# First Wo slices, two more Wo row places and the context loaded in another order; spare groups of FFN tile 0 one in three

## The edit

Rows 0 and 1 of Wo are loaded after the V transpose of tile 14 and ahead of the probabilities of that tile, instead of after the K transposes of tile 15. Two more row places lie in the space of the second context buffer (`ctx_b`), so that rows 2 and 3 have their own; these rows and the first context chunk are loaded ahead of the K transposes of tile 15. Rows 4 to 7 follow in the last pass, and the second context chunk waits until row 3 has been turned, since it overwrites its place. Each Wo row has its own semaphore. In FFN tile 0 the eight spare units move from two neighbouring pairs for each matrix to every third unit, and the second buffer `spare_b` is used for groups 5 and above instead of group 5 alone.

```diff
--- before.py
+++ after.py
@@ -133,6 +133,11 @@
         wo_rows, ctx_a, wo_t, ctx_b = carve(((2, H), F32), ((CT * TG, 2, KT, GROUPS), F16),
                                             ((2, KT, H), F16), ((CT * TG, 2, KT, GROUPS), F16))
         ctx_t = (ctx_a, ctx_b)
+        more_rows = ctx_b.rearrange("p a b k g -> p (a b k g)").bitcast(F32).rearrange("p (n h) -> p n h", h=H)
+
+        def wo_place(n):
+
+            return wo_rows[:, n % 2, :] if n % 4 < 2 or n >= 4 else more_rows[:, n % 2, :]
 
         q_raw, q_16, gu_t, down_t, g_acc, u_acc, h_sb, h_parts, down_tmp = carve(
             ((3, H), I32), ((3, H), F16), ((2, KT, P), F16), ((2, KT, P), F16), ((2, HALF), F32),
@@ -190,7 +195,7 @@
         ctx_stored = sem("ctx_stored")
         scales_loaded = sem("scales_loaded")
         xt_loaded = sem("xt_loaded")
-        wo_loaded = [sem(f"wo_loaded{k}") for k in range(2)]
+        wo_loaded = [sem(f"wo_loaded{k}") for k in range(KT)]
         wo_turned = sem("wo_turned")
         wo_hi = sem("wo_hi")
         wo_lo = sem("wo_lo")
@@ -438,7 +443,7 @@
             before = (0, 32)[t] if isinstance(t, int) and t < 2 else 36 * t - 6
             return before + sum(in_use(t, n) for n in range(slot + 1))
 
-        SPARE = ((4, 5, 10, 11, 20, 21, 26, 27), (8, 9))
+        SPARE = ((4, 7, 10, 13, 20, 23, 26, 29), (8, 9))
 
         def by_spare(t, kind, unit):
 
@@ -618,7 +623,7 @@
             def turn_wo(n2):
 
                 n, half = n2 // 2, n2 % 2
-                pe.wait_ge(wo_loaded[n % 2], 16 * (n // 2 + 1))
+                pe.wait_ge(wo_loaded[n], 16)
                 if n2 == 0:
 
                     pe.wait_ge(batch_out[1], TT * 3)
@@ -631,7 +636,7 @@
                     pe.wait_ge(wo_lo, n2 - 1)
                 for k in range(4):
                     last = turn(wo_bank(n2)[:, k * P:(k + 1) * P],
-                                wo_rows[:, n % 2, (4 * half + k) * P:(4 * half + k + 1) * P], ident32[:])
+                                wo_place(n)[:, (4 * half + k) * P:(4 * half + k + 1) * P], ident32[:])
                 last.then_inc(wo_turned, 1)
 
             def output_unit(n, ks):
@@ -963,7 +968,7 @@
 
                 mat, g, half = idx // 16, idx // 2 % 8, idx % 2
                 act.wait_ge(gu_done, units_made(t, GU_SLOT[idx]))
-                if g == 5:
+                if t == 0 and g >= 5:
                     dst = spare_b
                     if mat == UP:
                         act.wait_ge(spare_sum, half + 1)
@@ -1496,9 +1501,11 @@
                     .then_inc(ctx_loaded[c % 2], 16)
 
             def load_wo(n):
-                if n >= 2:
+                if n in (4, 5):
+                    sp.wait_ge(wo_turned, 2 * (n - 3))
+                elif n > 5:
                     sp.wait_ge(wo_turned, 2 * (n - 1))
-                sp.dma_start(wo_rows[:, n % 2, :], Wo[n * P:(n + 1) * P, :]).then_inc(wo_loaded[n % 2], 16)
+                sp.dma_start(wo_place(n), Wo[n * P:(n + 1) * P, :]).then_inc(wo_loaded[n], 16)
 
             def tile_2(i):
                 if not isinstance(i, int) or i + 1 < TT:
@@ -1506,32 +1513,35 @@
                 if not isinstance(i, int) or i > 1:
                     store_context(i - 2)
                 store_v(i - 1)
-                if not projects(i):
-                    load_wo(2)
                 turn_v(i - 1)
+                if ends(i):
+
+                    sp.wait_ge(unit_done, 6 * (TT - 1) + 2)
+                    load_wo(0)
+                    load_wo(1)
                 if not isinstance(i, int) or i + 1 < TT:
                     turn_x(i + 1)
                 if not projects(i):
-                    for n in range(3, KT):
+                    for n in range(4, KT):
                         load_wo(n)
                 for q in range(4):
                     turn_probs(i - 1, q)
                 if not isinstance(i, int) or i + 1 < TT:
                     store_xt(i + 1)
+                if ends(i):
+                    sp.wait_ge(ctx_stored, 64 * 2 * CT)
+                    load_context(0)
+
+                    sp.wait_ge(unit_done, 6 * (TT - 1) + 4)
+                    load_wo(2)
+                    load_wo(3)
                 if projects(i):
                     turn_k(i)
                 if not projects(i):
 
                     sp.wait_ge(unit_done, 6 * TT)
+                    sp.wait_ge(wo_turned, 8)
                     load_context(1)
-                if isinstance(i, int) and i == TT - 1:
-
-
-                    sp.wait_ge(unit_done, 6 * (TT - 1) + 2)
-                    load_wo(0)
-                    load_wo(1)
-                    sp.wait_ge(ctx_stored, 64 * 2 * CT)
-                    load_context(0)
 
             def first_tile():
                 store_xt(0)
```

## The program it belongs to

```python
xn = _layernorm(x)                                   # x: (4, 512, 1024)
q, k, v = (xn @ W.T + b for W, b in ((Wq, bq), (Wk, bk), (Wv, bv)))   # to (B, S, 32 heads, 32)
scores = einsum('bshd,bsgd->bshg', q, k) / sqrt(32)
attn = softmax(where(scores > 0.001, scores, -inf))
ctx = einsum('bshg,bsgd->bshd', attn, v)
y = x + (ctx @ Wo.T + bo)
# group-scaled int4 weights, group 128: gate, up are 3584 x 1024, down is 1024 x 3584
y = y + (silu(xn @ Wg.T) * (xn @ Wu.T)) @ Wd.T
```

## Where the time went without the edit

| what | value |
|---|---|
| time, median of 3 (us) | 2017.5 |
| the profiled execution's own time (us) | 2018.38 |
| its span in the trace (us) | 2016.6 |
| mean granted TensorE clock | 0.996 |
| TensorE busy | 98% of the span |
| VectorE, ScalarE, GpSimd busy | 80%, 59%, 68% |
| TensorE in the chain that ended last | 88% |
| TensorE busy, 600 to 650 us | 44.89 of 50 us, granted clock 0.97 |
| granted clock, 631 to 633 us | 0.50 |
| DMA busy share, 615 to 618 us | 0.94 |
| TensorE busy, 800 to 860 us | 17.51 + 16.04 + 18.35 of 60 us |
| TensorE busy, 900 to 920 us | 19.93 of 20 us |

### One profiled run, no edit

One profiled execution on the slowest core, in us unless ns is written; L12 is line 12 of the kernel. 1 busy time (PEld: TensorE's weight loads), 2 busy tenths in 40 slices (PEclk: granted clock), 3 DMA queues, 4 the chain that ended last, 5 costly groups with the idle time before them and its releaser, 6 DMA issues.

```text
span 2016.6 us, 36122 instructions
## 1 busy us (share of the span) xinstructions
PE 1975.8 (98%) x10368; PEld 948.6 (47%) x10368; DVE 1613.4 (80%) x1747; ACT 1183.5 (59%) x1934; POOL 1368.3 (68%) x782
## 2 busy tenths in 40 slices
PE   7999999999998999899999999999999999999997
PEld 5555555555554444344444444444444444444444
DVE  6778788887864100799999999999999999999997
ACT  4566666666755212566656666566665666666663
POOL 1455555555562000588889888898888988889898
PEclk9999999999999999999999999999999999999999
DMA  9686776777767552212212122121221212212136
GB/s 304 156 182 161 178 179 157 183 177 165 178 146 204 134 202 63 52 48 57 79 47 50 49 59 77 47 51 48 60 75 47 52 47 62 74 47 52 47 110 250
DMA packets 398869, 219.51 MB, mean 109 GB/s; under 512 B 335984, under 2 KB 372848, under 8 KB 396784
## 3 DMA queue, kind: packets, MB, share of 16 engines
q1 hardware_dynamic: 398832, 219.02, 41.6%
HBM read 96.29 MB, written 41.94 MB: 69 GB/s over the span
## 4 chain that ended last, share of the span: by engine, by line
PE 88%; DVE 6%; issue 3%; POOL 1%; ACT 1%; DMA 0%; DVEq 0%; SPq 0%; ACTq 0%; POOLq 0%
PE banks L710 34%; PE banks L554 24%; PE banks L735 16%; PE banks L652 8%; DVE lower L1211 5%; PE banks L570 1%; PE banks L603 1%; PE banks L587 1%; PE banks L538 1%; POOL acc L1311 1%; DVE wt L1085 0%; PE banks L768 0%; DMA lower<-in_L_attn_Wo_dram 0%; PE banks L633 0%; DMA x_tile<-in_L_attn_x_dram 0%
## 5 line engine op out<-in xcount | busy, mean ns | idle before, releaser
L710 PE MATMUL banks<-xt,lower 128*128 128x512 f16 x3584 | 855.4, 379 | 12.0 <-DVE lower L1211 6.8
L1311 POOL TENSOR_TENSOR acc<-acc,lower 128x1024 f32<-128x1024 f32 x326 | 766.8, 2364 | 130.0 <-ACT lower L1006 130.0
L1006 ACT ACTIVATE lower<-banks,down_scale 128x512 f32<-128x512 f32 x652 | 412.8, 684 | 366.9 <-PE banks L735 287.8
L1211 DVE SCALAR_TENSOR_TENSOR lower<-banks,gate_scale,lower 128x1024 f32<-128x1024 f32 x386 | 472.8, 1277 | 147.8 <-PE banks L710 147.5
L710 PEld LDWEIGHTS banks<-xt,lower 128*128 128x128 f16 x3584 | 344.1, 98 | 454.6 <-DVE lower L1211 67.6
L554 PE MATMUL banks<-wt,xt_tile 128*128 128x512 f16 x2304 | 527.5, 379 | 0.0
L1211 DVE SCALAR_TENSOR_TENSOR lower<-banks,up_scale,lower 128x1024 f32<-128x1024 f32 x388 | 475.4, 1278 | 30.9 <-PE banks L710 27.1
L735 PE MATMUL banks<-lower 128*128 (+1 forms) x1792 | 458.8, 379 | 1.0 <-ACT lower L1006 0.6
L1269 POOL TENSOR_TENSOR stacks<-unit,stacks 128x512 f16<-128x512 f32 x192 | 236.9, 1259 | 276.4 <-ACT stacks L830 276.4
L554 PEld LDWEIGHTS banks<-wt,xt_tile 128*128 (+1 forms) x2304 | 218.0, 98 | 228.3
L735 PEld LDWEIGHTS banks<-lower 128*128 (+1 forms) x1792 | 171.0, 98 | 217.6 <-ACT lower L1006 11.2
(11 more groups left out here) (60 smaller groups left out, 1285.4 us busy)
## 6 DMA issues: line engine op xcount, KB each, us to landing
v_scratch<-stacks SPq DMA_DIRECT2D x16, 1024.0 KB, 3.9
lower<-in_L_ffn_gate_q_dram SPq DMA_DIRECT2D x28, 512.0 KB, 3.7
lower<-in_L_ffn_up_q_dram SPq DMA_DIRECT2D x28, 512.0 KB, 4.4
lower<-in_L_ffn_down_q_dram SPq DMA_DIRECT2D x28, 512.0 KB, 3.9
x_tile<-in_L_attn_x_dram SPq DMA_DIRECT2D x16, 512.0 KB, 3.8
xt_scratch<-xt_tile SPq DMA_DIRECT2D x16, 512.0 KB, 3.2
ctx_scratch<-ctx_parts SPq DMA_DIRECT2D x64, 128.0 KB, 2.1
lower<-ctx_scratch SPq DMA_DIRECT2D x4, 2048.0 KB, 8.5
```

The source lines that it names most:

```text
L710: last = mm(psum[:, 2 * (slot % 3) + c, :], gu_t[:, mat, g, :], xt[:, (2 * half + c) * CT:(2 * half + c + 1) * CT, part, g, :], start=(par ...
L1006: run(down_tmp[:, buffer, c * BANK:(c + 1) * BANK], psum[:, 6 + c, :], ACT.Copy, scale=scale)\
L1211: v.scalar_tensor_tensor(out=acc_of[:, half, :], in0=gu_pair(slot % 3), scalar=scale[:, :, :].rearrange("p t k -> p (t k)")[:, bass.ds(t * ...
L1311: g.tensor_tensor(acc[:, half, ho, :], acc[:, half, ho, :], down_tmp[:, buffer, :], ALU.add).then_inc(down_added, 1)
```

## Timing with the edit

The kernel needs nearly the same time, 0.15% less.

The kernel after takes 2014.44 us (median of 22 runs, 2013.22 to 2016.26), the kernel before 2017.41 us beside it (22 runs). The ratio is 0.9985, with a 95% interval of 0.9978 to 0.9991: 3.0 us less, or 0.15%. The profiled execution took 2014.66 us, its span is 2013.1 us, and the mean granted clock is 0.996, as before.

A forecast was written before the change was run, and what follows sets the result against it. The prediction took TensorE, busy 98% of the span, as the bound. In the Wo pass 5.7 us less 2 us left 3.7 us; FFN tile 0 added 2 us, 5.7 us in sum: 2012.0 us, range 2008.5 to 2015.5 us.

The forecast's parts named there:

- The old waits go: Start of the Wo pass: early loads remove waits of 1.48 and 2.51 us and 1.69 us of slow clock, 5.7 us.
- The K transposes come late: Scores at 619.36 us: K transposes queued behind 3 MB land near 621 us, so 2 us is charged for a new wait.
- No clock loss behind the new wait: First scores of the Wo pass: 2 us charged for the wait on K transposes, a clock fall only in the slower case.
- bad case: K transposes land 5 us late, TensorE's clock falls, FFN tile 0 waits more: about 2019 us; slower had chance 0.06.
- FFN tile 0 gives 2 us net: FFN tile 0: spreading spare units shortens TensorE's waits for VectorE's additions; about 1 us given back, 2 us taken.
- The 1 us charged for the copy of unit 20: FFN tile 0: this copy must follow the SiLU, which waits for GpSimd's sums, giving back about 1 us.
- The FFN tiles behind are bound by TensorE and keep the gain: FFN tiles after tile 0: bound by TensorE, they keep the summed gain of 5.7 us.

## Review

### Why the prediction was right in direction and too high in size

The forecast was 2012.0 us, 5.5 us less than before; the kernel took 2014.44 us, 3.0 us less than the 2017.41 us beside it. That is inside the stated range of 2008.5 to 2015.5 us, but 0.15% is a change of less than 0.2%, which the forecast had given a chance of only 0.22. **The main cause of the measured gain is the spreading of the spare groups in FFN tile 0**: with that alone the kernel took 2014.49 us, ratio 0.9986 to before, while the whole change has 0.9985. **The new order of the loads gave nothing that can be measured** (2017.11 us alone, ratio 0.9995 with an interval of 0.9986 to 1.0004), because it put 3 MB ahead of the K transposes of the last tile.

- *The old waits go: 1.48 us for the context, 2.51 us for Wo row 2 and 1.69 us of half clock, 5.7 us in all.* Right. Neither wait is in the trace after, and they could all be saved: with the K transposes issued ahead of the 3 MB, the stretch from the first to the sixth Wo transpose fell from 16.70 us to 10.65 us, 6.05 us less, and the kernel took 2009.3 us, ratio 0.9958.

- *The K transposes come late: 2 us.* Right in mechanism, too small in size. They landed at 621.9 us. The forecast wrote 621 us, but its own terms (the probabilities' end at 609 us, 8 us for the 3 MB and 5 us for the transposes) add up to 622 us, 2.6 us behind the scores' start at 619.36 us. In the trace the scores could have started at 618.94 us (618.31 plus 0.63), and the wait is 3.25 us. That the order of issue makes this wait is shown by two runs that change nothing else: with the K transposes first the wait is gone though the same 3 MB follow at once, and with 1 MB moved behind them it is 0.77 us. So sharing the DMA engines with transfers issued later doesn't explain it. Whether a second queue would have let the transposes past the 3 MB was not tried. The Trainium skill, "DMA: Bandwidth & Descriptors", section "Queues, rings and completion order", says that each DMA engine takes the descriptors of its ring in order; the trace agrees, in that the context, the two Wo rows and the two transposes landed in the order of their issue, at 614.1, 616.3, 617.6, 619.5 and 621.9 us.

- *No clock loss behind the new wait.* This is the step that failed. The forecast took the half clock away with the old waits and put it only into its bad case. In the profile after, the clock fell to 0.50 during the 3.25 us wait, and the work from the first scores to the third took 7.19 us. The same work at full clock, behind a wait of only 0.77 us (with 1 MB moved behind the K transposes), took 4.38 us, so 2.81 us went to the clock. Wait and clock together are 6.06 us, against the 2 us charged. By the whole stretch from the first to the sixth Wo transpose it is 5.51 us (16.16 us against 10.65 us with the K transposes first), as about half a microsecond of waiting for VectorE fell inside the new wait: nearly all that the old waits had cost. The granted clock is 1.00 up to 621.2 us, 0.50 from 621.4 to 628.0 us and 1.00 again from 628.2 us. The Trainium skill, "TensorE: Matmul & The Clock Gate", section "Part 1: The HAM clock gate", says that half speed is the default state and that activity releases the throttle; the trace agrees, in that the clock fell with TensorE idle and rose again with TensorE busy since 622.19 us. In the other three profiles with such a fall it came 0.4 to 0.9 us behind the end of a wait, with TensorE busy again.

- *FFN tile 0 gives 2 us net.* Right in direction, a little too low. The stretch from the first FFN matmul to the first down unit of tile 1 fell from 53.06 to 50.45 us: 2.61 us. As foreseen, the wait of 0.91 us at unit 5 stayed, since units 2 and 3 are both added by VectorE and unit 5 reuses the banks of unit 3 across the unused down place; the wait at unit 17 fell from 1.27 to 0.69 us, where 0.9 us had been expected. The 1 us charged for the copy of unit 20, which had to follow the SiLU, was not paid: unit 22, which takes the banks of unit 20, waits 0.19 us, the same as before. What had not been counted is the first pair of tile 1, whose wait fell from 1.27 to 0.84 us, because tile 0 now ends with two additions in a row on VectorE and not four.

- *The FFN tiles behind are bound by TensorE and keep the gain.* Right: from the first down unit of tile 1 to the end the two kernels take 1160.97 and 1161.21 us.

By the traces the two halves come to 2.61 us and 0.54 us; the latter says little by itself. Single profiles with the loads of before took 16.70 and 15.18 us in that stretch, those with the loads of after 16.16 and 15.09 us, so the spread with the same loads (1.1 to 1.5 us) is larger than the difference between them. It comes mainly from the clock. The half clock lengthened the matmuls by 1.69 us in both profiles with the loads of before, but in one of them (only the spare groups moved) this fell ahead of the wait for Wo row 2 and shortened it, from 2.51 to 1.16 us. With the loads of after it cost 2.81 us in one profile and 1.65 us in the other.

### What to carry to other kernels

Where all transfers are issued into one queue, as here, loading something earlier can delay what is issued behind it. Before a load is moved ahead, list what now stands behind it and when that is due: here the same early loads were worth nothing ahead of the K transposes and some 5 us behind them (2014.44 us against 2009.3 us). And count a wait of TensorE with the clock that it may cost: the waits of 3.25 and 3.34 us lengthened the stretch by 5.5 and 4.4 us, against the order without a wait, and the wait of 0.77 us by 0.2 us. Look at where such a stretch lies, too: ahead of a later wait, as in the kernel with only the spare groups moved, the 1.69 us of half clock were taken out of that wait. When an engine that is fast enough on average holds back TensorE, look at how its work is bunched: the same eight units given away, one in three instead of in pairs, took 2.61 us off the first two tiles.

### What the hardware showed that was not expected

A DMA transpose behind bulk transfers was held at its issue, and not only late in its landing: the first K transpose kept the queue for 9.79 us, against 1.98 us at most in the kernel before, and everything that SyncE had to issue behind it waited as well. Its issue ended about when the last bulk transfer ahead of it landed: at 617.5 us with Wo row 3 landed at 617.6 us, and, with 2 MB ahead instead of 3 MB, at 615.1 us after 7.40 us, with the context landed at 615.3 us.

The clock fell once in each of four profiles, and not at the same point of the waits: in the kernel after at 621.2 us, 2.3 us into its wait of 3.25 us; with only the loads moved 0.6 us behind the end of a wait of 3.34 us; in the kernel before 0.9 us behind the end of the wait of 2.51 us; and with only the spare groups moved 0.4 us behind the end of a wait of 1.32 us. It stayed at 1.00 in the two profiles in which the longest wait up to the sixth Wo transpose was 0.52 and 0.77 us, and in one of them also through the later wait of 0.95 us. How long it stayed low was not the same either: in successive stretches of 2 us the kernel after shows 0.81, 0.50, 0.50, 0.50 and 0.99 (from 620 us), and the kernel with only the loads moved, which has nearly the same wait, shows 0.93, 0.50, 0.72 and 1.00 (from 622 us). What decides between the two was not tried.
